# Query sums of the graph layer taken from x with a row prepared in layer 0

**Profiler page.** How to read it: one execution, slowest core, us unless ns; L and a number is a source line. 1 busy time by engine, 2 the same in 40 slices (tenths; PEclk the granted TensorE clock), 3 DMA queues, 4 the chain that set the end, 5 groups by cost and what they waited for, 6 DMA issues and landing times.

```text
span 551.5 us, 11735 instructions; the slowest of 8 cores (547.0 to 551.5 us)
## 1 busy us (share of the span) xinstructions
PE 508.8 (92%) x4410; PEld 344.4 (62%) x4410; DVE 457.1 (83%) x891; ACT 429.2 (78%) x743; POOL 291.9 (53%) x207
## 2 busy tenths in 40 slices
PE   6969899999998998989999999899999899999994
PEld 4536566666667974656667676545856566667663
DVE  4799799999769776999999999584249998999977
ACT  4488799998738846899999998495247999999970
POOL 5255276676832118997675706476124466664431
PEclk8998899999999999999999999999999999999998
DMA  6793965675615403624341505300028484733432
GB/s 201 186 221 96 276 126 154 117 167 111 119 45 220 153 2 102 166 40 115 38 117 21 119 17 79 133 2 0 2 68 200 77 155 78 153 76 62 77 59 76
DMA packets 102807, 58.25 MB, mean 106 GB/s; under 512 B 86720, under 2 KB 93632, under 8 KB 102624
## 3 DMA queue, kind: packets, MB, share of 16 engines
q1 hardware_dynamic: 102624, 57.45, 44.1%
q0 software_dynamic: 128, 0.07, 0.1%
HBM read 25.97 MB, written 1.05 MB: 49 GB/s over the span
## 4 chain that ended last, share of the span: by engine, by line
PE 60%; DVE 16%; ACT 12%; issue 5%; DMA 3%; SPq 2%; POOL 0%; DVEq 0%; POOLq 0%; ACTq 0%
PE bank_tr L960 18%; PE bank_sc L527 11%; PE bank_o L1036 9%; PE bank_sc L951 9%; DVE probs L1438 7%; ACT probs L1288 5%; PE bank_o L967 5%; DVE pt L629 3%; PE bank_sc L1172 2%; ACT pt L1252 2%; PE bank_tr L1075 2%; PE bank_sc L1169 2%; DMA pt<-w_o_both 1%; DVE pt L1495 1%; ACT pt L578 1%
## 5 line engine op out<-in xcount | busy, mean ns | idle before, releaser
L1288 ACT ACTIVATE probs<-probs,low_units 128x1024 f32<-128x1024 f32 x168 | 192.5, 1146 | 16.5 <-DVE low_units L1438 13.8
L1438 DVE CUSTOM_DVE_ANT_0 probs<-bank_sc,ring_adj 128x1024 f32<-128x1024 f32 x168 | 203.0, 1215 | 1.1 <-PE bank_sc L951 0.6
L960 PE MATMUL bank_tr<-ident,probs 128*128 128x128 f32 x1248 | 170.1, 277 | 12.9 <-ACT pt L1252 5.9
L960 PEld LDWEIGHTS bank_tr<-ident,probs 128*128 128x128 f32 x1248 | 141.3, 142 | 57.5 <-issue 20.7
L951 PE MATMUL bank_sc<-k_cat,q_cat 96*128 96x512 f16 (+1 forms) x384 | 112.4, 382 | 7.2 <-DVE low_units L1438 5.9
L1495 DVE COPY pt<-bank_tr 128x512 f32<-128x512 f32 x144 | 99.0, 687 | 21.5 <-PE bank_tr L960 19.2
L1252 ACT ACTIVATE pt<-bank_tr 128x512 f32<-128x512 f32 x168 | 97.7, 588 | 19.8 <-PE bank_tr L960 19.1
L1036 PE MATMUL bank_o<-pt,v_sb 128*32 128x256 f32 x1216 | 101.3, 387 | 0.0
L967 PE MATMUL bank_o<-pt,v_parts 128*32 128x256 f16 x480 | 65.6, 276 | 4.0 <-DMA pt<-w_o_both 2.3
L967 PEld LDWEIGHTS bank_o<-pt,v_parts 128*32 128x32 f16 x480 | 41.0, 96 | 34.4 <-issue 30.1
L951 PEld LDWEIGHTS bank_sc<-k_cat,q_cat 96*128 96x128 f16 (+1 forms) x384 | 34.5, 98 | 27.4 <-DVE low_units L1438 10.9
(11 more groups left out here) (146 smaller groups left out, 816.0 us busy)
## 6 DMA issues: line engine op xcount, KB each, us to landing
ring_adj<-in_adj SPq DMA_DIRECT2D x32, 512.0 KB, 4.7
q_cat<-pt SPq DMA_DIRECT2D x30, 128.0 KB, 2.9
staged<-in_w_late SPq DMA_DIRECT2D x15, 256.0 KB, 4.0
k_cat<-pt SPq DMA_DIRECT2D x18, 128.0 KB, 2.3
k_cat<-pt SPq DMA_DIRECT2D x9, 256.0 KB, 4.2
x_sb<-in_x_rows SPq DMA_DIRECT2D x1, 1024.0 KB, 7.7
rows<-in_rows SPq DMA_DIRECT2D x1, 896.0 KB, 7.2
pt<-in_w_first SPq DMA_DIRECT2D x3, 256.0 KB, 5.6
```

The source lines that it names most:

```text
L960: last = pe.transpose(bank_tr[:, turn.bank((*key, i)), q * P:(q + 1) * P], src[:, (4 * i + q) * P:(4 * i + q + 1) * P], ident[:, :])
L1288: act.activation(probs_slot(a, s), probs_slot(a, s), ACT.Exp, scale=-1.0, bias=lift_slot(s) if by_dma(a, s) else low_slot(s), accum_out=su ...
L1438: dve.tensor_tensor_reduce(probs_slot(a, u), bank_sc[:, 2 * (u % 2):2 * (u % 2) + 2, :], ring_adj[:, tile % 4, :], -1.0, BIG, ALU.add, ALU ...
```

**Timings so far.**

| what | value |
|---|---|
| time, median of 3 runs | 553.7 us (551.89 to 553.98) |
| profiled execution, its time | 553.55 us |
| profiled execution, its span on the slowest core | 551.5 us |
| PE busy | 508.8 us (92%) |
| DVE busy | 457.1 us (83%) |
| ACT busy | 429.2 us (78%) |
| POOL busy | 291.9 us (53%) |

**Reference program.**

```python
x = L0_attention(x, adj)              # 8 heads, log(adj) bias, out + x
# graph layer
feat_proj = einsum('bnh,oh->bno', x, fc_w) + fc_b
q = einsum('bnh,oh->bno', feat_proj, q_w) + q_b      # one number per row
k = einsum('bnh,oh->bno', feat_proj, k_w) + k_b      # one number per column
masked = q + swapaxes(k, 2, 1) + (1.0 - adj) * -1e9
masked = where(masked >= 0, masked, 0.01 * masked)
x = einsum('bnm,bmh->bnh', softmax(masked), feat_proj) + x
x = L2_transformer(x, adj)            # two layer norms, GELU feed-forward
x = L3_attention(x, adj)              # layer norm at the end
```

**Change tried.**

- A second row is prepared beside the one for k: `kw_product` also multiplies `fc_w` by `q_w` (two f32 matmuls of 256 columns more), `take_kw` copies the result to `rows`, `spread_kw` spreads `q_w`, `q_offset` makes the constant, and the first load of rows brings one row more.
- `q_row(n)` multiplies a tile of x with that row and sums. Six tiles are taken in steps 49, 51, 57, 59, 64 and 66 of layer 0, the last two after the split of x transposed; one pair of instructions then adds the constant for all eight tiles.
- `k_product(1)` stands ahead of all four feature products, and 13 warming matmuls are left out.
- In the eight steps the feature copies come at steps 0 and 1 behind the minimum, the `q_rows` of steps 2 and 3 are gone, and ACT makes the f16 copy of the features at step 1.
- The per-partition gain and shift of layer 2's x transposed use Identity in place of Prelu with alpha 1.

```diff
+QUERY_AT = [49, 51, 57, 59, 64, 66]
...
     ring.add((1, "k", 0), "act")
     for i in (2, 3):
         ring.add((1, "xT", i), "lo", split=True)
-    for i in (0, 1):
-        ring.add((1, "feat", i), "dve")
     ring.add((1, "k", 1), "act")
-    for i in (2, 3):
+    for i in range(4):
         ring.add((1, "feat", i), "dve")
...
-FIRST_ROWS, LATER_ROWS = 3, 2
+FIRST_ROWS, LATER_ROWS = 4, 2
...
-            act_split(act, ring, (layer, "xT", i), xT_half(i, 0), ACT.Prelu, bias=col(shift, i % 2),
-                      scale=col(gain, i % 2), alpha=1.0)
+            act_split(act, ring, (layer, "xT", i), xT_half(i, 0), ACT.Identity, bias=col(shift, i % 2),
+                      scale=col(gain, i % 2))
...
+                for co in range(DC):
+                    last = pe.matmul(out[:, D:2 * D], qw_rep[:, co, :], fc_rows[:, co, :],
+                                     start=(co == 0), stop=(co == DC - 1))
                 last.then_inc(pe_turn, 1)
...
             layer1_turn_x(1)
-            features((0, 1))
             k_product(1)
-            features((2, 3))
-            keep_warm(13)
+            features(range(4))
...
+                    if a == 0 and s in QUERY_AT:
+                        q_row(QUERY_AT.index(s))
...
-            def q_rows(i):
-
-                dve.wait_ge(dense_free["dve"], dense.nth[dense.index[(1, "feat", i)]])
-                dve_row_sums(dve, own, v_sb, rows[:, R_QW], range(2 * i, 2 * i + 2), q_sums)
+            def q_row(n):
+
+                dve.wait_ge(v_x, 2 * (n // 2) + 2)
+                own.wait()
+                own.mark(dve.tensor_tensor_reduce(rows[:, R_BV1], x_sb[:, n, :], rows[:, R_FEATURE_Q], 1.0, 0.0,
+                                                  ALU.mult, ALU.add, q_sums[:, n:n + 1]))
...
                 for c in range(DC):
                     dve.tensor_copy(kw_rep[:, c], col("kw", c).to_broadcast([P, P])).then_inc(consts, 1)
+                    dve.tensor_copy(qw_rep[:, c], col("qw", c).to_broadcast([P, P])).then_inc(consts, 1)
...
+            def q_offset():
+
+                own.mark(dve.tensor_tensor_reduce(qw_products, first_rows[:, R_FIRST_FCB], first_rows[:, R_FIRST_QW], 1.0,
+                                                  0.0, ALU.mult, ALU.add, col("q_const")))
+                own.wait()
+                own.link(dve.tensor_scalar(col("q_const"), col("q_const"), col("qb"), None, ALU.add))
...
+                own.mark(dve.tensor_copy(rows[:, R_FEATURE_Q], bank_tr[:, turn.bank(key), D:2 * D]))
...
             dve_split_xT(dve, dense, 1, 1)
-            take_features(0)
-            q_rows(0)
-            take_features(1)
-            q_rows(1)
-            q_row_add(slice(0, 4))
+            for n in (NT - 2, NT - 1):
+                q_row(n)
+            q_row_add(slice(0, NT))
...
-                if s == 1:
-                    features_lo(0)
-                if s in (2, 3):
-                    q_rows(s)
-                    q_row_add(slice(2 * s, 2 * s + 2))
                 if s < NT:
                     dve.wait_ge(v_low, UNITS + s + 1)
                     link(dve.tensor_tensor(low[:, s:s + 1], low[:, s:s + 1], row_add[:, s:s + 1], ALU.subtract))
...
-                if s == 0:
-                    take_features(2)
-                    take_features(3)
+                if s < 2:
+                    take_features(2 * s)
+                    take_features(2 * s + 1)
+                if s == 1:
+                    features_lo(0)
```

On ScalarE the order within the first steps follows:

```diff
-            features_hi(1, slice(0, 4))
...
-                    act.wait_ge(v_rowadd, max(s // 2, 1))
+                    act.wait_ge(v_rowadd, 1)
...
+                if s == 1:
+                    features_hi(1, slice(0, 4))
+                if s < 2:
+                    weigh(s)
...
-                if s < NT:
-                    act.wait_ge(a_leaky, s + 1)
...
+                if 2 <= s < NT:
+                    weigh(s)
```

More of the change, by code:

```diff
@@ L229 @@
                ("bq2", "L3_gnn_bq", DC), ("bk2", "L3_gnn_bk", DC), ("g1", "L2_gnn_g1", DC), ("b1", "L2_gnn_b1", DC),
-               ("g2", "L2_gnn_g2", DC), ("b2", "L2_gnn_b2", DC), ("bf1", "L2_gnn_bf1", FC), ("kw", "L1_gnn_k_w", DC),
+               ("g2", "L2_gnn_g2", DC), ("b2", "L2_gnn_b2", DC), ("bf1", "L2_gnn_bf1", FC), ("kw", "L1_gnn_k_w", DC), ("qw", "L1_gnn_q_w", DC),
                ("wga", "L0_gnn_w_g", DC), ("wgc", "L0_gnn_w_g", DC), ("soul", "L0_gnn_b_g", 1), ("qb", "L1_gnn_q_b", 1), ("kb", "L1_gnn_k_b", 1)]
@@ L237 @@
 NCOLS_IN = _at
-for _name, _n in (("sbq0", DC), ("sbq1", DC), ("sbq2", DC), ("log_eps", 1), ("minus_half", NT), ("k_const", 1)):
+for _name, _n in (("sbq0", DC), ("sbq1", DC), ("sbq2", DC), ("log_eps", 1), ("minus_half", NT), ("k_const", 1), ("q_const", 1)):
     COLS[_name] = _at
@@ L245 @@
                "L2_gnn_bf2", "L3_gnn_bv", "L3_gnn_bo", "L3_gnn_gamma", "L3_gnn_beta"]
-FIRST_ROWS, LATER_ROWS = 3, 2
-R_KW, R_BV0, R_FIRST_FCB = range(FIRST_ROWS)
-R_FCB, R_QW, R_BV1, R_BO1, R_BF2, R_BV2, R_BO2, R_GAMMA, R_BETA = range(len(ROW_SOURCES) - LATER_ROWS)
+FIRST_ROWS, LATER_ROWS = 4, 2
+R_KW, R_BV0, R_FIRST_FCB, R_FIRST_QW = range(FIRST_ROWS)
+R_FCB, R_FEATURE_Q, R_BV1, R_BO1, R_BF2, R_BV2, R_BO2, R_GAMMA, R_BETA = range(len(ROW_SOURCES) - LATER_ROWS)
 R_BO = (None, R_BO1, R_BO2)
@@ L323, in graph_layers @@
     first_rows = flat[:, 14592:14592 + FIRST_ROWS * D].rearrange("p (i d) -> p i d", i=FIRST_ROWS)
-    kw_products = flat[:, 16128:16384]
+    kw_products, qw_products = flat[:, 16128:16384], flat[:, 15872:16128]
+    qw_rep = flat[:, 15616:15872].rearrange("p (c n) -> p c n", c=DC)
     kw_rep = flat[:, 14336:14592].rearrange("p (c n) -> p c n", c=DC)
@@ L465, in graph_layers @@
     SOUL_ROWS, SOUL_DMAS = 4, 4 * 16
-    SBQ_DONE, WG_DONE, KW_DONE = 5, 9, 9 + DC
+    SBQ_DONE, WG_DONE, KW_DONE = 5, 9, 9 + 2 * DC
     def sp_stack(sp, layer, w, g, halves):
@@ L633, in dve_split_xT @@
             dve_split(dve, ring, (layer, "xT", i), xT_half(i, 0), xT_half(i, 1))
[L635 to L639, removed]
     def dve_row_add(dve, own, add):
@@ L701, in _ @@
                 if u == 60:
-                    sp.dma_start(rows[:, 0:2], t["rows"][LATER_ROWS:LATER_ROWS + 2].partition_broadcast(P)
+                    sp.dma_start(rows[:, 0:1], t["rows"][LATER_ROWS:LATER_ROWS + 1].partition_broadcast(P)
                                  ).then_inc(rows_in, 16)
@@ L1358, in features_hi, with weigh @@
                 act.activation(gat_v[:, 0, tiles], v_sb[:, tiles, :], ACT.Copy).then_inc(a_gat_v, 1)
-            features_hi(1, slice(0, 4))
+            def weigh(s):
+                buf = probs[:, s % PROBS, :]
+                act.wait_ge(a_leaky, s + 1)
+                act.wait_ge(v_low2, s + 1)
+                act.activation(buf, buf, ACT.Exp, scale=-1.0, bias=low2[:, s:s + 1], accum_out=sums[:, s:s + 1]
+                               ).then_inc(a_exp, 1)
             for s in range(NT + 1):
@@ L1376, in _ @@
                     take_turned(("gat", n, 1), gat_pt[:, n % 2, 4:8, :])
-                if s < NT:
-                    act.wait_ge(a_leaky, s + 1)
-                    act.wait_ge(v_low2, s + 1)
-                    act.activation(buf, buf, ACT.Exp, scale=-1.0, bias=low2[:, s:s + 1], accum_out=sums[:, s:s + 1]
-                                   ).then_inc(a_exp, 1)
+                if 2 <= s < NT:
+                    weigh(s)
             act_take_xT(act, dense, 2, 0, "g1", "b1")
@@ L1597, in take_features @@
                 dve_take_rows(dve, dense, (1, "feat", i), i, rows[:, R_FCB:R_FCB + 1])
-            def q_rows(i):
-                dve.wait_ge(dense_free["dve"], dense.nth[dense.index[(1, "feat", i)]])
-                dve_row_sums(dve, own, v_sb, rows[:, R_QW], range(2 * i, 2 * i + 2), q_sums)
+            def q_row(n):
[3 more added lines that the diff above has]
+                                                  ALU.mult, ALU.add, q_sums[:, n:n + 1]))
             def q_row_add(tiles):
                 own.wait()
-                own.link(dve.tensor_scalar(row_add[:, tiles], q_sums[:, tiles], col("qb"), None, ALU.add))
+                own.link(dve.tensor_scalar(row_add[:, tiles], q_sums[:, tiles], col("q_const"), None, ALU.add))
                 dve.tensor_scalar(leaked_add[:, tiles], row_add[:, tiles], -LEAK, None, ALU.mult
@@ L1681, in _ @@
             dve_split_qk(dve, dense, 0, range(2, FIRST_QK))
+            q_offset()
             attention(0, {6: spread_kw,
```

**Predicted.** DVE was taken to set the pace up to the graph layer's first product, PE from there on. The terms -1.1 + 1.0 gave about -0.1 us, so 553.6 us, range 551.2 to 555.6 us.

**Effect.** The edit cost 0.9% of the run time.

The changed kernel takes 557.75 us (median of 5 runs, 556.48 to 560.51) against 553.33 us for the kernel before (551.77 to 553.98). The ratio is 1.009, with a 95% interval of 1.0067 to 1.0113. At 553.33 us that is 5.0 us, or 4.4 us by the two medians.

The account below looks back on a forecast made before the run.

Parts of the forecast that it names:

- a gain of 1.1 us between the layers: Between layer 0 and the graph layer's first product: fewer sums on DVE bring that product 1.1 us earlier.
- a cost of 1.0 us in layer 0: In layer 0: 0.6 us for PE's two more matmuls plus 0.4 us for DVE's four sums.
- the term of 0.4 us for four sums: In layer 0, steps up to 59: four sums are 1.7 us of DVE, of which 0.4 us is counted.
- 0.6 us were expected to arrive: In layer 0: two more f32 matmuls of 256 columns are 0.87 us of PE, of which 0.6 us is counted.
- The prediction's way to the slower side: Layer 0's pipeline absorbs nothing: all 2.6 us come through against 1.1 us won, giving 555.2 us.
- The first minimum was expected 1.3 us earlier: Graph layer's first minimum on DVE: about 1.3 us earlier, near 162.4 us instead of 163.70 us.
- The walk of the queues: Up to the split of the first turned tile: queues walked with row lengths put it at about 171.2 instead of 172.26 us.
- PE as full behind the first product: From the graph layer's first product on: PE is busy throughout, so later DVE savings buy nothing; only that product's start counts.
- Identity for Prelu: Replacing Prelu by Identity was counted as nothing.

**Why the prediction was wrong.**

The forecast was 553.6 us, no change, as a gain of 1.1 us between the layers against a cost of 1.0 us in layer 0. Measured were 557.75 us against 553.33 us.

**The main cause: four sums in the middle of layer 0 cost 2.81 us, of which 1.97 us are waits for GpSimd.** The prediction took a sum at the 0.42 us that it had in the trace before, where it ran at a moment with GpSimd idle, counted 1.7 us for the four and expected all but 0.4 us of that to vanish in slack. This is the step that failed: the term of 0.4 us for four sums measured 2.81 us. Without any wait they still cost 0.84 us, twice the 0.4 us; the waits, which the sum did not have at all, are the larger part. Among the units of layer 0, GpSimd splits probabilities and weights. Two of the four sums took 1.31 and 1.29 us there, each ending about 0.27 us after a GpSimd instruction. Together the four were 1.95 us longer than at 0.42 us each. At steps with an idle GpSimd they took 0.41 or 0.42 us each, and the stretch of layer 0 from the 49th to the 64th minimum fell from 30.65 to 28.68 us; with the sums after the last unit it was 27.85 us, as in the kernel before, and on six of eight cores the stretch behind was no longer either. The Trainium skill's page "SBUF — State Buffer", section "Who interferes with whom", says that a DVE instruction with two inputs in SBUF contends with a GpSimd instruction that reads SBUF, and that the later one is blocked until the first is through. By that rule the trace agrees: the sum, which reads `x_sb` and `rows`, waits, and the minimum, with one input in PSUM, keeps its 1.21 us.

**The slack of layer 0 was over-estimated for PE too.** The two more matmuls were sized rightly at 0.87 us, but 0.6 us were expected to arrive, and 0.87 us did. With the pair of matmuls issued twice the stretch grew by another 0.87 us. The prediction's way to the slower side, that nothing is absorbed, put 2.6 us through for matmuls and sums together; 0.87 + 2.81 = 3.7 us came, because the waits were not in its sum. It was not right otherwise either: apart from the waits, half of the sums' 1.7 us was absorbed.

**The first product did not come 1.1 us earlier.** The first minimum was expected 1.3 us earlier and came 0.90 us earlier. It waited for the k row: DVE stood idle for 0.34 us ahead of it on every core until ACT had copied that row. The first of the two remaining sums waited for GpSimd as well (1.07 us), but with DVE idle behind it that cost nothing. The walk of the queues, which put the first split 1.1 us earlier, failed. It did not allow enough for ACT's f16 copy of the features behind the second leak step, and DVE's leftover split waited 0.64 us for it, ahead of the third minimum. Besides, on six of eight cores, before on four, a small instruction of DVE (one or two numbers per partition) waited 0.7 us or more for GpSimd ahead of the first split. The distance from the last group's output to the first split is 15.69 us against 15.40 us, so 0.3 us lost. With the sums as changed, but the feature products, their copies and the warming matmuls in the order of before, it is 13.96 us. The saving on DVE was real, 1.4 us in the mean of the cores; the order in which the copies were rearranged ate it. Of these 1.4 us 0.3 us do not reach the first product, whose last transposes then wait for ACT.

**The clock was not in the sum.** The prediction took PE as full behind the first product and did not ask what it did ahead of it. With 13 warming matmuls gone and the product waiting longer, PE was busy in 2.95 of 6 us, and five of eight cores ran part of the next work at the 1.2 GHz level, against one before; from the first split to the last sum they took 1.5 to 2.9 us longer than the others. In the mean of the cores that stretch grew by 0.99 us over the kernel before. With eight more warming matmuls in the wait, no core had it and all took 33.7 us. The Trainium skill's page "TensorE: Matmul & The Clock Gate", section "Part 1: The HAM clock gate", says that the clock is halved when PE has recently been idle; the trace agrees, with a mean granted clock of 0.56 on core 2 between 175 and 178 us, though on core 5, with the same 2.31 us of idle time ahead of the last transposes, it did not fall.

**What held.** Behind the first product PE sets the pace: from the first split to the last sum the stretch is about 33.7 us on undisturbed cores before and after. Identity for Prelu is worth nothing: the scaled instruction takes 0.78 us in both.

**What stays open.** The stretch up to the 17th minimum was 54.5 us in the mean of the cores before and 55.1 to 56.0 us in the profiles of the changed kernel and all the others. It varies by several us from core to core, with one profile of each kernel, so whether the larger first load of rows or the added constant costs some tenths was not settled. More than tenths is unlikely: the kernel with the sums after the last unit and the old order around the features still has both, and averaged over all cores and runs its span is 548.27 us (11 runs) against 549.12 us before (15 runs), 0.85 us less, where its stretches behind the 17th minimum give 0.6 to 1.0 us less. Its ratio is 0.9988. Why four sums still cost 0.84 us at steps with an idle GpSimd was not taken apart either.

**What to carry to other kernels.**

Price an instruction at the place where it will run: a DVE instruction with two operands in SBUF that takes 0.42 us beside an idle GpSimd took 1.3 us beside a busy one, so look at GpSimd's timeline before choosing a slot. Free time at a drain, here 2 us at a time after the last unit, is worth more than a share of slack among units, where four sums cost 0.84 us even without waits; look at GpSimd there too. When work is taken away in front of a product, check how busy PE is while it waits. Compare stretches between landmarks on all cores; they show 0.02 us where the time of the slowest core shows a microsecond.

**What the runs showed of the hardware that was not expected.**

- A wait for GpSimd does not depend on the size of the waiting instruction. The subtraction of one element per partition on line 1729, both operands in SBUF, took 0.87 us at 171.56 us, where the others took 0.16 us; GpSimd's instruction on line 782 ran from 170.63 to 172.41 us.
- GpSimd waits too. That instruction took 1.78 us in place of its usual 1.04 us, and DVE's minimum with both operands in SBUF ran from 170.30 to 171.52 us.
- The waits are so regular that the stretch of 30.65 us repeats within 0.03 us on seven of eight cores. On the eighth it is 31.81 us: there the four sums took 0.62, 0.73, 0.95 and 1.78 us, and a part of the stretch had the lower clock.
- The lower clock catches single cores and not all: with the same program five of eight cores took 35.2 to 36.6 us and three 33.7 us, and the kernel with four sums after the last unit, whose order around the features is the same, had seven. The length of the wait alone does not decide it: one core of the changed kernel kept its clock with PE idle for 2.31 us ahead of the last transposes, like the five that lost it.
